# A batch's MLP products moved one step behind its norm in a software-pipelined transformer kernel

## The chip, the cores and the metric

One core of a Trainium2 chip. The metric is the device time of one execution in microseconds (us); the kernel before has a median of 1107.33 us over 3 runs (1102.65 to 1107.39).

## The reference, cut to what matters

x has 4 batches of 512 tokens and 128 features. Three blocks run one after the other: a two-layer transformer ("ffn") on the normalised x with half its result added, a causal attention with 16 heads of 8, and the same two-layer transformer with the same weights again.

```
x = x + 0.5 * ffn(layernorm(x))          # block 0: layers L = 0, 1
x = x + attention(layernorm(x))
x = x + 0.5 * ffn(layernorm(x))          # block 1: layers L = 2, 3

# one layer of ffn; shift_token moves the upper 64 features one token on
qkv = shift_token(x) @ wqkv              # 8 heads of 64
q, k = l2norm(q) * qs, l2norm(k) * ks, rotated
o = local_attention(q, k, v)             # windows of 64 tokens, with the one before
x = x + o @ wo
h = layernorm(shift_token(x)) * lg + lb
a, g = split(h @ w1 + b1)                # 2 x 341
x = x + (a * gelu(g)) @ w2 + b2
```

## The kernel before

Everything stays in SBUF: x and the layers' streams y and z lie transposed, features on the 128 partitions, a batch's 512 tokens along the row. A layer goes over tiles of 128 tokens: batch b = 0 to 3 and tile j = 0 to 3, numbered n = 16 L + 4 b + j. The order of the work is written out by hand, one program for each engine, joined by counting semaphores.

A **step** (L, b, j) works on five tiles at once (`stages`, line 364): t0 is the tile of the step, t1 to t4 the ones one to four steps back. t0 gets its q, k, v products, the norms of its heads and `normalise` on DVE (line 1209, semaphore qn_done); t1 the rotation (POOL: sine product, line 1564, and sum, line 1577; DVE: cosine product, line 1223, and sum, line 1234) and its transposes (line 597); t2 the scores on PE (lines 607, 620, 622), row maxima on DVE (line 1252), exponentials on ACT (line 998), and the scaling of the probabilities on POOL (line 1583); t3 the transposes of the probabilities (line 636) and the products with the values, P·V (line 651); t4 the projection with wo (line 659) and the residual on DVE (lines 1274, 1275), which writes z. SP copies values across the window's edge (lines 531, 532).

When t4 is the last tile of a batch (`mlp_due`, j = 3), z of that batch, which is the one before the step's own, is complete, and the step also does the batch's **norm and MLP**. The norm is spread through the step: centre product (PE, line 666), copy hc (DVE, line 1282), squares (ACT, line 1040), mean product (PE, line 671), logarithm and exponential (ACT, lines 1022, 1026), and the normalised tile hn (DVE, line 1287), which stands on DVE ahead of the sum of squares of t0. The **MLP's products** stand at the end of the step on every engine: on PE behind P·V three products for g into PSUM banks 3, 4 and 7 (line 686), three for a into banks 2, 0 and 1 (line 693), three with w2 into bank 5 (line 699); on ACT three gelus (line 1049), between a table load for the gelu and one back (line 1051); on DVE three products (line 1295), and the two sums that write y (lines 1299, 1301). The banks are those of the step's own scores, values, q, k and transposes, so the MLP waits for their evictions: exp_done, v_ready (bank 2), qn_done (banks 0 and 1), oev_done (bank 7). The transposes of the probabilities of the following step wait for y_ready, since they write bank 5.

On DVE a j = 0 step begins with the low part of its tile (line 1191); for j = 1 to 3 it is made in the step before.

Each layer runs batch 0 as straight code and batches 1 to 3 in a hardware loop of three trips, four steps each (`layers`). The pipeline runs on from one layer of a block to the next. Behind the second layer of a block come four **drain** steps, in which no new tile starts; between them stand pieces of what follows. In block 0 this is the norm and q, k, v of batch 0 of the attention, for which PE's first piece is the centre product of x (line 748) ahead of drain step 0; in block 1 it is the transposes of the finished x for the output (line 733) and their evictions (line 1140). Both need the halves: x += 0.5 y on DVE (`add_half`, lines 1406, 1408), which for batches 0, 1 and 2 stand ahead of drain step 0. An MLP runs at the end of the last live step (batch 2) and of drain step 3 (batch 3). Eight MLPs run in a block, 16 in all.

## Time and profile before

| | before |
|---|---|
| median of 3 runs | 1107.33 us (1102.65 to 1107.39) |
| profiled execution | 1108.2 us |
| its span | 1105.6 us |
| PE / DVE / ACT / POOL busy | 970.3 / 814.5 / 675.4 / 435.6 us |
| mean granted clock of TensorE | 0.943 |

The span is the profiled execution from its first to its last recorded instruction; the rows further down count from its start. PE is TensorE, DVE VectorE, ACT ScalarE, POOL GpSimd, SP SyncE. A granted clock of 1.00 is 2.4 GHz and 0.50 is 1.2 GHz. Busy shares are averages over stages with different limits, so they do not tell which engine sets the time of a stage. Ends of matmuls are modelled.

### The profile page before, as it was taken

The page shows a single profiled execution, that of the slowest core. Times are in us where ns is not written, and L with a number is a line of the kernel's source. Part 1 is how long each engine was busy: PE and PEld are TensorE (multiplying, and loading weights), DVE is VectorE, ACT ScalarE, POOL GpSimd, SP SyncE. Part 2 cuts the span into 40 slices and gives each one's busy share as a digit, 9 for nine tenths or more (in the row PEclk, how much of TensorE's full clock was granted, in tenths as well). Part 3 has the DMA queues.
Part 4 walks back from the last instruction along what each step waited for, and adds up shares of the span by engine and source line. Part 5 has one row for each costly group of instructions (what it writes and reads, how often), then busy time and mean ns, then how long its engine had stood idle before and what let it go on. Part 6 is the DMA issues. An engine that isn't in the chain of part 4 may idle for free. (4 is left out here: it accounts for less than half of the span.)

```text
span 1105.6 us, 23922 instructions
## 1 busy us (share of the span) xinstructions
PE 970.3 (88%) x8487; PEld 667.3 (60%) x8487; DVE 814.5 (74%) x1365; ACT 675.4 (61%) x1839; POOL 435.6 (39%) x355
## 2 busy tenths in 40 slices
PE   6778999989999986789999997789999999999966
PEld 3666667676676745245656553676766767676652
DVE  4788879797787873476867754887877978788752
ACT  3457677767766754334655464577677667777742
POOL 3455456354554632210100004573645436364510
PEclk8789999999999998769989899899999999999996
DMA  7001000010100100211202010010101001000110
GB/s 220 21 20 29 20 19 19 20 30 21 30 19 19 28 9 16 81 44 46 71 19 88 3 59 10 20 25 17 27 20 28 20 20 31 19 19 20 28 34 15
DMA packets 30476, 36.06 MB, mean 33 GB/s; under 512 B 5527, under 2 KB 21191, under 8 KB 30407
## 3 DMA queue, kind: packets, MB, share of 16 engines
q1 hardware_dynamic: 28935, 34.62, 12.0%
q8 instruction: 41, 0.67, 0.3%
q10 hardware_dynamic: 1152, 0.52, 0.2%
q14 instruction: 28, 0.23, 0.1%
q0 software_dynamic: 320, 0.01, 0.0%
HBM read 7.68 MB, written 1.05 MB: 8 GB/s over the span
## 5 line engine op out<-in xcount | busy, mean ns | idle before, releaser
L998 ACT ACTIVATE arena<-PS,arena 128x128 f32<-128x128 f32 x512 | 180.3, 378 | 146.4 <-DVE arena L1252 146.4
L1564 POOL TENSOR_TENSOR arena<-arena,sinT 128x512 f32<-128x512 f32 x128 | 187.5, 1486 | 187.3 <-DVE arena L1209 187.3
L1583 POOL TENSOR_TENSOR arena<-arena 128x1024 f32<-128x1024 f32 x64 | 121.4, 1897 | 71.2 <-DVE arena L1260 71.2
L620 PEld LDWEIGHTS PS<-arena 128*64 128x64 f32 x1024 | 112.3, 139 | 44.5 <-issue 40.2
L620 PE MATMUL PS<-arena 128*64 128x128 f32 x1024 | 126.4, 277 | 13.8 <-DVE arena L1244 12.2
L622 PE MATMUL PS<-arena 128*64 128x128 f32 x1024 | 127.7, 279 | 0.0
L1577 POOL TENSOR_TENSOR arena<-arena 128x256 f32<-128x256 f32 x64 | 70.0, 1094 | 145.0 <-DVE arena L1223 141.5
L622 PEld LDWEIGHTS PS<-arena 128*64 128x64 f32 x1024 | 112.2, 139 | 0.0
L998 ACT ACTIVATION_READ_ACCUMULATOR arena<-PS,arena 128x1 f32 x512 | 111.1, 217 | 0.0
L597 PE MATMUL PS<-C,arena 128*128 128x128 f32 x512 | 70.4, 282 | 37.2 <-POOL arena L1577 29.1
L578 PE MATMUL PS<-wqkv_s,h_in 128*128 128x512 f32 x192 | 90.0, 469 | 11.8 <-DVE h_in L1191 8.1
L597 PEld LDWEIGHTS PS<-C,arena 128*128 128x128 f32 x512 | 58.1, 145 | 65.1 <-POOL arena L1577 36.0
L1252 DVE TENSOR_REDUCE arena<-PS 128x4 f32<-128x512 f32 x128 | 84.1, 684 | 13.0 <-PE PS L622 11.6
L1209 DVE TENSOR_TENSOR arena<-PS,arena 128x1024 f32<-128x1024 f32 x64 | 78.3, 1223 | 18.9 <-ACT arena L970 18.8
L1123 ACT ACTIVATE arena<-PS 128x1024 f32<-128x1024 f32 x64 | 65.0, 1024 | 43.8 <-PE PS L816 43.5
L1223 DVE TENSOR_TENSOR arena<-arena,cosT 128x1024 f32<-128x1024 f32 x64 | 88.1, 1376 | 0.7
L800 PE MATMUL PS<-arena 72*128 72x128 bf16 (+3 forms) x256 | 73.9, 332 | 13.1 <-DVE arena L1468 4.1
L1197 DVE TENSOR_REDUCE arena<-arena 128x16 f32<-128x1024 f32 x64 | 76.3, 1192 | 9.4 <-ACT arena L952 9.4
L651 PE MATMUL PS<-arena 128*64 128x64 f32 x2048 | 73.7, 225 | 7.8 <-ACT arena L1008 2.8
L580 PE MATMUL PS<-wqkv_s,h_in 128*128 128x512 f32 x192 | 78.5, 409 | 0.0
L579 PE MATMUL PS<-wq_low,h_in 128*128 128x512 f32 x192 | 78.1, 407 | 0.0
L952 ACT ACTIVATE arena<-PS 128x1024 f32<-128x1024 f32 x64 | 66.9, 1045 | 18.4 <-PE PS L580 17.7
(154 smaller groups left out, 2169.9 us busy)
## 6 DMA issues: line engine op xcount, KB each, us to landing
arena<-arena SPq DMA_DIRECT2D x128, 128.0 KB, 2.3
arena<-nsq SPq DMA_DIRECT2D x72, 128.0 KB
arena<-in_L_ffn_wqkv_dram SPq DMA_DIRECT2D x4, 768.0 KB, 5.8
out_dram<-arena SPq DMA_DIRECT2D x4, 256.0 KB, 2.3
arena<-constants_dram SPq DMA_DIRECT2D x1, 768.0 KB, 6.8
arena<-arena SPq DMA_DIRECT2D x48, 4.0 KB, 1.7
w_s<-in_L_ffn_w_dram SPq DMA_DIRECT2D x1, 682.0 KB, 8.1
arena<-in_L_attn_x_dram ACTq DMA_DIRECT2D x8, 64.0 KB, 3.5
```

What stands on the lines that cost most here:

```text
L578: mm(out, hi, w_hi, start=True, stop=False)
L579: mm(out, hi, w_lo, start=False, stop=False)
L580: return mm(out, lo, w_hi, start=False, stop=True)
L597: last = tr(tr_ps[:, i * 128:(i + 1) * 128], qr[:, i * 128:(i + 1) * 128], ident)
L620: mm(o[0:64].rearrange("p (a c) -> p a c", a=2), qz[:, h, 0:64], split, start=False, stop=h % 4 == 3)
L622: last = mm(o[64:128], qz[:, h, 64:128], keys, start=False, stop=h % 4 == 3)
L998: last = A(p_s[:, k, h, :], sc_ps[:, h * 128:(h + 1) * 128], ACT.Exp, bias=nmax[:, k, h:h + 1], accum_out=den[:, k, h:h + 1])
L1209: V.tensor_tensor(qn.rearrange("p (g d) -> p g d", d=DH), qk_ps.rearrange("p (g d) -> p g d", d=DH), rn.rearrange("p (g o) -> p g o", o=1) ...
L1223: V.tensor_tensor(rc.rearrange("p (c h d) -> p c h d", c=2, h=HEADS), qn.rearrange("p (c h d) -> p c h d", c=2, h=HEADS), cosT[:, L % 2, j ...
L1252: V.reduce_max(nmax[:, k, h], PS[:, 3 + half, :].rearrange("p (h n) -> p h n", h=4), AX, negate=True).then_inc(max_done if half else maxlo ...
L1564: last = P.tensor_tensor(rs[:, 512 * c:512 * c + 512].rearrange("p (h a d) -> p h a d", h=HEADS, a=2), swapped, sinT[:, L % 2, j, c, :].re ...
L1583: P.tensor_tensor(p_s[:, k, :, :], p_s[:, k, :, :], rden[:, k, :].rearrange("p (h o) -> p h o", o=1).broadcast_to((128, HEADS, 128)), ALU. ...
```

## The change

The norm stays in the j = 3 step. The MLP's products, gelus and sums of the same batch go to the end of the next step, (L, b + 1, 0), on PE, ACT and DVE; there the batch's last tile is five tiles back (`behind`). Only in the drain's last step, j = 3, they still follow the norm of the same step. The waits inside the MLP are restated for the new place, and the transposes of the probabilities wait for y_ready at j = 1 in place of j = 0.

The loop changes on PE, ACT and DVE, not on POOL: batch 0 and step (1, 0) are straight code, the loop has two trips of the steps (b, 1), (b, 2), (b, 3), (b + 1, 0), and steps 1 to 3 of batch 3 are straight code again (`layer_steps`). In the drain the MLP of batch 2 now runs at the end of drain step 0. So DVE's halves of batches 0 and 1 stand ahead of drain step 0 and that of batch 2 ahead of step 1; PE's centre product in block 0 and the output transposes of batches 0 and 1 in block 1 go from ahead of step 0 (and 1) to ahead of step 1, and the evictions of these outputs ahead of step 2.

```diff
             return [(L, b, j) if live else None] + [tile(L, b, j, k) if live or j < k else None
                                                    for k in range(1, 5)]
 
+        def behind(L, b, j, live):
+
+            if j == 0:
+                return tile(L, b, j, 5)
+            return tile(L, b, j, 4) if j == 3 and not live else None
+
+        def layer_steps(engine, step, L, prologue=lambda j: None, first=lambda: None):
+
+            for j in range(4):
+                step(L, 0, j)
+                prologue(j)
+            first()
+            step(L, 1, 0)
+            with engine.Fori(1, BATCH - 1) as b:
+                for j in range(1, 4):
+                    step(L, b, j)
+                step(L, b + 1, 0)
+            for j in range(1, 4):
+                step(L, BATCH - 1, j)
+
         def windows(t, ahead):
 
             L, b, j = t
@@ -622,7 +642,7 @@
                         last = mm(o[64:128], qz[:, h, 64:128], keys, start=False, stop=h % 4 == 3)
                     last.then_inc(sc_done if c else sclo_done, 1)
 
-            def p_transposes(t, newer, behind):
+            def p_transposes(t, newer, older):
                 n = num(t)
                 pe.wait_ge(pn_done, n + 1)
                 if newer is not None:
@@ -630,8 +650,8 @@
                     pe.wait_ge(qzhi_done, m + 1)
                     pe.wait_ge(qzlo_done, m + 1)
                     pe.wait_ge(kt_done, m + 1)
-                if t[2] == 1 and behind is not None:
-                    pe.wait_ge(y_ready, y_after(behind[0], behind[1]))
+                if older is not None:
+                    pe.wait_ge(y_ready, y_after(older[0], older[1]))
                 for h in range(HEADS):
                     last = tr(tr_ps[:, h * 128:(h + 1) * 128], p_s[:, t[2] % 2, h, :], ident)
                 last.then_inc(pttr_done, 1)
@@ -670,30 +690,34 @@
                 pe.wait_ge(csq_done, q + 1)
                 mm(o_ps, mean, nsq[:, 0, :], start=True, stop=True).then_inc(var_done, 1)
 
-            def mlp(t, newest, live):
+            def mlp(t, L0, b0, j0, live):
 
 
                 L, b, _ = t
                 q, nq, l = norm_index(L, b), 4 * L + b, L % 2
                 g_ps, a_ps = (PS[:, 3, :], PS[:, 4, :], PS[:, 7, :]), (PS[:, 2, :], PS[:, 0, :], PS[:, 1, :])
+                newest = num((L0, b0, j0))
+                last_step = j0 == 3
+                if last_step:
+                    newest = num(t) + 1
                 pe.wait_ge(hn_done, q + 1)
                 for m in range(3):
                     if m == 0:
-                        pe.wait_ge(exp_done, newest - 1 if live else newest + 1)
-                    if m == 2 and live:
+                        pe.wait_ge(exp_done, newest if last_step else newest - 1)
+                    if m == 2 and not last_step:
                         pe.wait_ge(oev_done, newest - 2)
                     o = HID + HO[m]
                     mm(g_ps[m][0:HB[m]], w1_s[:, l, o:o + HB[m]], hn[:, :], start=True,
                        stop=True).then_inc(g_done, 1)
                 for m in range(3):
                     if m == 0:
-                        pe.wait_ge(v_ready, newest + 1)
+                        pe.wait_ge(v_ready, newest + 1 if live else newest)
                     if m == 1:
-                        pe.wait_ge(qn_done, newest + 1)
+                        pe.wait_ge(qn_done, newest + 1 if live else newest)
                     mm(a_ps[m][0:HB[m]], w1_s[:, l, HO[m]:HO[m] + HB[m]], hn[:, :], start=True,
                        stop=True).then_inc(a_done, 1)
                 for evicted in (qzhi_done, qzlo_done, kt_done):
-                    pe.wait_ge(evicted, newest if live else newest + 1)
+                    pe.wait_ge(evicted, newest)
                 for m in range(3):
                     pe.wait_ge(u_done, 3 * nq + m + 1)
                     last = mm(PS[:, 5, :], w2_s[0:HB[m], l, m, :], u_s[0:HB[m], m, :],
@@ -708,7 +732,7 @@
                 if t4 is not None:
                     project(t4)
                 if t3 is not None:
-                    p_transposes(t3, t2, tile(L, b, j, 5) if j == 0 else None)
+                    p_transposes(t3, t2, tile(L, b, j, 6) if j == 1 else None)
                 if t0 is not None:
                     q_product(t0)
                 if mlp_due:
@@ -723,8 +747,9 @@
                     pe.wait_ge(lnr_done, norm_index(t4[0], t4[1]) + 1)
                 if t3 is not None:
                     pv(t3)
-                if mlp_due:
-                    mlp(t4, num(t0 if live else t4), live)
+                t5 = behind(L, b, j, live)
+                if t5 is not None:
+                    mlp(t5, L, b, j, live)
 
             def output(b):
 
@@ -819,39 +844,35 @@
             def drain(block_no, j):
 
 
-                if j == 0:
-                    pe.wait_ge(qn_done, 32 * (block_no + 1))
-                    pe.wait_ge(v_ready, 32 * (block_no + 1))
                 if block_no == 0:
-                    for what in {0: ["centre"], 1: [], 2: ["variance"], 3: ["q", "k", "v"]}[j]:
+                    for what in {0: [], 1: ["centre"], 2: ["variance"], 3: ["q", "k", "v"]}[j]:
                         slot(what, 0)
                     if j == 3:
                         pe.wait_ge(m_f, 2)
                         pe.wait_ge(m_vp, 1)
                 else:
-                    if j < 3:
-                        output(j)
-                    else:
+                    for b in {0: [], 1: [0, 1], 2: [2], 3: []}[j]:
+                        output(b)
+                    if j == 3:
                         pe.wait_ge(out_sb, 3)
 
             def layers(block_no):
                 for L in (2 * block_no, 2 * block_no + 1):
-                    for j in range(4):
-                        base = block_no * SECOND_NORM
-                        if L % 2 == 0 and j == 0:
-                            pe.wait_ge(lnr_done, base + 3)
-                        step(L, 0, j)
+                    def prologue(j):
                         if L == 0 and j == 0:
                             weights()
                         if L == 0 and j == 1:
                             pe.wait_ge(folded, 1)
                             pe.wait_ge(masks_done, 1)
                             pe.wait_ge(rest_loaded, 16 * len(load_rest))
-                    if L == 0:
-                        pe.wait_ge(scaled, 2)
-                    with pe.Fori(1, BATCH) as b:
-                        for j in range(4):
-                            step(L, b, j)
+
+                    def first():
+                        if L == 0:
+                            pe.wait_ge(scaled, 2)
+
+                    if L % 2 == 0:
+                        pe.wait_ge(lnr_done, block_no * SECOND_NORM + 3)
+                    layer_steps(pe, step, L, prologue, first)
                 for j in range(4):
                     drain(block_no, j)
                     step(L, BATCH, j, live=False)
@@ -1074,8 +1095,9 @@
                 if t0 is not None:
                     norms_of_heads(t0)
                     v_evict(t0)
-                if mlp_due:
-                    mlp(t4)
+                t5 = behind(L, b, j, live)
+                if t5 is not None:
+                    mlp(t5)
 
             def slot(what, n):
                 bank = bank_of(what, n)
@@ -1132,8 +1154,9 @@
                         slot(what, 0)
                     if j == 3:
                         second_part(0)
-                elif j:
-                    output(j - 1)
+                else:
+                    for b in {0: [], 1: [], 2: [0, 1], 3: [2]}[j]:
+                        output(b)
 
             def output(b):
                 act.wait_ge(out_ps, b + 1)
@@ -1141,13 +1164,11 @@
 
             def layers(block_no):
                 for L in (2 * block_no, 2 * block_no + 1):
-                    for j in range(4):
-                        step(L, 0, j)
+                    def prologue(j):
                         if L == 0 and j == 1:
                             scale_w1()
-                    with act.Fori(1, BATCH) as b:
-                        for j in range(4):
-                            step(L, b, j)
+
+                    layer_steps(act, step, L, prologue)
                 for j in range(4):
                     drain(block_no, j)
                     step(L, BATCH, j, live=False)
@@ -1397,8 +1418,9 @@
                     if L == 0:
                         block_norm(L // 2 * SECOND_NORM + 2, 2)
                     block_norm(L // 2 * SECOND_NORM + 3, 3)
-                if mlp_due:
-                    mlp(t4)
+                t5 = behind(L, b, j, live)
+                if t5 is not None:
+                    mlp(t5)
 
             def add_half(b, k):
 
@@ -1475,9 +1497,8 @@
                 last.then_inc(m_max, 1)
 
             def drain(block_no, j):
-                if j == 0:
-                    for b in range(3):
-                        add_half(b, block_no)
+                for b in {0: [0, 1], 1: [2], 2: [], 3: []}[j]:
+                    add_half(b, block_no)
                 if block_no == 0 and j == 3:
                     for what in ("variance", "q", "k"):
                         slot(what, 0)
@@ -1485,19 +1506,19 @@
 
             def layers(block_no):
                 for L in (2 * block_no, 2 * block_no + 1):
-                    for j in range(4):
-                        step(L, 0, j)
+                    def prologue(j):
                         if L == 0 and j == 0:
                             weights()
                         if L == 0 and j == 1:
                             fold()
-                    if L == 0:
-                        tables(1)
-                        dve.wait_ge(rest_loaded, 16 * len(load_rest))
-                        split_w(1)
-                    with dve.Fori(1, BATCH) as b:
-                        for j in range(4):
-                            step(L, b, j)
+
+                    def first():
+                        if L == 0:
+                            tables(1)
+                            dve.wait_ge(rest_loaded, 16 * len(load_rest))
+                            split_w(1)
+
+                    layer_steps(dve, step, L, prologue, first)
                 for j in range(4):
                     drain(block_no, j)
                     step(L, BATCH, j, live=False)
```

## Rows read from the trace of the kernel before

**Rows 1.** The page, busy time of the engines over the span.

```profile
PE 970.3 (88%) x8487; PEld 667.3 (60%) x8487; DVE 814.5 (74%) x1365; ACT 675.4 (61%) x1839; POOL 435.6 (39%) x355
```

**Rows 2.** Stretches, qn to qn: us; busy PE, PEld, DVE, ACT, POOL; clock; DMA.

```profile
146.95:159.06 12.11, 11.54 (x85) 7.57 (x81) 9.20 (x14) 9.61 (x28) 5.37 (x5) 1.00 0.11 25
159.06:174.91 15.85, 15.39 (x137) 10.39 (x137) 12.26 (x21) 10.56 (x29) 5.38 (x5) 1.00 0.06 14
174.91:184.87 9.96, 9.07 (x111) 7.49 (x107) 8.83 (x14) 6.96 (x24) 7.23 (x5) 1.00 0.12 26
184.87:194.59 9.72, 8.56 (x101) 6.97 (x99) 8.77 (x15) 6.79 (x24) 7.14 (x5) 1.00 0.12 27
194.59:206.71 12.12, 11.54 (x85) 7.58 (x81) 9.20 (x14) 9.61 (x28) 5.38 (x5) 1.00 0.11 25
206.71:222.48 15.77, 15.22 (x136) 10.31 (x135) 12.31 (x20) 10.49 (x29) 5.37 (x5) 1.00 0.07 16
...
232.58:242.68 10.10, 8.72 (x104) 7.12 (x102) 9.81 (x14) 6.91 (x24) 5.38 (x5) 1.00 0.11 24
```

**Rows 3.** Time line of PE, MLP of batch 0: start, us, instruction.

```profile
154.83 1.15 PE L651 MATMUL PS<-arena 128*64 128x64 f32 x32 [0.18 <-ACT rstd L1022]
156.02 2.83 PE L686 MATMUL PS<-hn,w_s 128*114 128x512 f32 x6
161.26 2.82 PE L699 MATMUL PS<-arena,w_s 114*128 114x512 f32 x6
```

**Rows 4.** Time line of DVE, same place.

```profile
155.29 0.67 DVE L1287 TENSOR_TENSOR hn<-hc,rstd 128x512 f32<-128x512 f32 x1
165.66 0.29 DVE L1191 TENSOR_TENSOR h_in<-yT,h_in 128x128 fp32r<-128x128 f32 x1
```

**Rows 5.** Time line of PE, P·V of three steps without a norm.

```profile
181.46 1.15 PE L651 MATMUL PS<-arena 128*64 128x64 f32 x32
...
191.17 1.15 PE L651 MATMUL PS<-arena 128*64 128x64 f32 x32
...
238.98 1.15 PE L651 MATMUL PS<-arena 128*64 128x64 f32 x32
```

**Rows 6.** Time lines of DVE, PE and ACT, drain of block 1.

```profile
1044.23 1.23 DVE L1209 TENSOR_TENSOR arena<-PS,arena 128x1024 f32<-128x1024 f32 x1 [0.53 <-ACT arena L970]
...
1052.06 0.68 DVE L1406 SCALAR_TENSOR_TENSOR xT<-yT,xT 64x512 f32<-64x512 f32 x1
...
1056.31 1.29 DVE L1252 TENSOR_REDUCE arena<-PS 128x4 f32<-128x512 f32 x2
...
1061.67 1.15 PE L651 MATMUL PS<-arena 128*64 128x64 f32 x32
1062.75 0.66 PE L733 MATMUL PS<-C,xT 128*128 128x128 f32 x4
...
1065.64 0.37 ACT L998 ACTIVATE arena<-PS,arena 128x128 f32<-128x128 f32 x1 [1.67 <-DVE arena L1252]
```

**Rows 7.** Time lines of DVE, tables at the start, and of POOL beside them.

```profile
63.24 0.28 DVE L1318 TENSOR_TENSOR cosT<-arena,qks 128x128 f32<-128x128 f32 x1
...
63.72 1.36 DVE L1318 TENSOR_TENSOR cosT<-arena,qks 128x128 f32<-128x128 f32 x1
...
63.58 2.62 POOL L1564 TENSOR_TENSOR arena<-arena,sinT 128x512 f32<-128x512 f32 x2 [2.66 <-DVE arena L1209]
```

**Rows 8.** Drain of block 0, time lines, and one stretch with its clock.

```profile
397.76 1.23 DVE L1209 TENSOR_TENSOR arena<-PS,arena 128x1024 f32<-128x1024 f32 x1 [0.53 <-ACT arena L970]
...
407.13 2.05 PE L748 MATMUL PS<-xT,C 128*128 128x512 f32 x2 [3.12 <-DVE xT L1408]
...
420.37 0.37 ACT L998 ACTIVATE arena<-PS,arena 128x128 f32<-128x128 f32 x1 [0.53 <-DVE arena L1252]
...
407.10:410.50 3.40, 3.37 (x10) 1.35 (x12) 2.66 (x4) 0.00 (x0) 0.00 (x0) 0.50 0.00 0
```

**Rows 9.** Time line of PE, the last MLP.

```profile
1087.22 5.44 PE L686 MATMUL PS<-hn,w_s 128*114 128x512 f32 x6 [2.21 <-issue]
```

## The prediction

> **What bounds the kernel now.** The page comes first, to see where one limit could lie: PE is busy 88% of the span [rows 1]. That share is an average, so the next view is a table of stretches, one for each step of the layers. I cut it at the ends of `normalise` on DVE (line 1209, "qn" below), because POOL's sine product and the MLP's second product wait for it and the next step's row maxima stand behind it. Four steps of a batch take 12.11, 15.85, 9.96 and 9.72 us [rows 2], 47.64 in all, and later batches in the loops show the same. The first stretch ends in the j = 3 step, which carries the norm; the second holds the MLP, then the j = 0 step up to its qn. PE is busy 15.39 of the 15.85 us, but only 8.56 of the 9.72. So PE is the bound where the MLP stands, and a chain through POOL, PE, ACT and DVE is the bound elsewhere.
>
> The time lines of PE and DVE around one MLP show why. The P·V products (line 651) end at 155.98; the MLP's products start at 156.02 and run without a gap until 164.08, that is 8.06 us [rows 3]. The normalised tile hn is written by 155.96, no later than P·V ends, and qn of this step comes at 159.06 [rows 2, 4]. So **the MLP waits for nothing today**: not for hn, and not for qn, which comes while its first products run. That covers the lateness of the norm step: qn comes 3.08 us after P·V there, against 2.26 in an ordinary step (P·V ends at 182.61, qn 184.87) [rows 2, 5].
>
> **The change, part by part.**
>
> *What stays.* The centre and mean products, the copies and ACT's roots stay in the j = 3 step, ahead of its qn, and nothing there is reordered. Its 12.11 us stay. There are 16 MLPs before and after, each with its nine products, three gelus, two table loads, three products and two sums on DVE; none issues a DMA. SP's copies of the values go by v_ready and pv_done of the tiles, whose order does not change, and their data is needed three steps later; POOL's program is untouched. Both queues are passed at no cost.
>
> *What moves.* Per block of two layers eight MLPs run: six go from a j = 3 step to the j = 0 step behind it, the seventh into the first step of the drain, the eighth stays.
>
> *The j = 3 step and the next, with no MLP between.* Scores of the j = 0 step can start when k is evicted, so at qn they are done; DVE has the low part (0.29 us [rows 4]) and the maxima. From there I take an ordinary step. Three of them give the distance from qn to the end of P·V: 182.61 - 174.91 = 7.70, 192.32 - 184.87 = 7.45 and 240.13 - 232.58 = 7.55 [rows 2, 5]. Two kinds are among them, by who gets through first, POOL's sine product or DVE's cosine product: in the first two POOL is busy 7.23 and 7.14 us and DVE 8.83 and 8.77, in the third POOL 5.38 and DVE 9.81, for the same work [rows 2]. With the low part ahead of it DVE's product will come 0.3 us later than today and find POOL's second one running, so I take the third kind, 7.55, with 7.45 and 8.0 (7.70 and the low part) as bounds.
>
> *The MLP in the j = 0 step.* Its inputs are there: hn since the step before; v and qn come within 2.55 us of P·V (242.68 against 240.13), while the first three products take 2.83 [rows 2, 3, 5]. It is again 8.06 us of solid PE. From the end of P·V in the step with the MLP to the next qn took 174.91 - 155.98 = 18.93 us. The low part at the head of the next step is gone from DVE (0.29), but this stretch is PE's own: it goes straight on through scores, projection, transposes and products. I count nothing for it, and 0.29 at best.
>
> *The wait that moves.* The transposes of the probabilities wait for y at j = 1 instead of j = 0. Ahead of them on PE stand scores and projection, under which DVE's two sums are done; if they were not, the tile's products and qn behind the transposes would be late by the rest of those sums.
>
> *Sum of a window* of steps 3, 0, 1, 2: 12.11 + 7.55 + 18.93 + 9.96 = 48.55, against 47.64: **+0.91 us**. In words: before, the late qn and the MLP overlap; after, the late qn is paid in full and the MLP covers only an ordinary tail. Where the following batch is the straight first one of the odd layer, the window was 12.12 + 15.77 + 10.10 + 10.10 = 48.09 (the step ahead of the last row takes as long as it) [rows 2], so +0.46. Ten windows of the first kind and two of the second: 9.1 + 0.9 = **+10.0 us**. With 7.45 and 0.29 gained it is +5.3; with 8.0, +15.4.
>
> *The peeled steps.* PE, ACT and DVE get more straight code and a loop of two trips. A straight and a looped step with an MLP take 15.77 and 15.85 [rows 2], so I price this at nothing; 0.1 us on each of 12 windows either way is its bound.
>
> *The drains.* In block 1 the MLP of batch 2 now follows P·V of the drain's first step. Count from qn at 1045.46 [rows 6]. DVE first does two halves of the residual, 4 x 0.68 = 2.7. They run while POOL does its sine pair. No row shows those two together; before, the halves came after POOL was done. The nearest row is at the start, where DVE's table products, with two operands in SBUF like the halves, met the same pair and one grew from 0.28 to 1.36 us [rows 7]. I take 1.08 us twice, once for each product of the pair, with 0 and 2.5 as bounds. Then from the row maxima to the end of P·V, 1062.82 - 1056.31 = 6.51; the MLP, 8.06; one more batch of output transposes, 0.66; and from these to the exponentials 1065.64 - 1062.75 = 2.89 [rows 6]. Sum 1068.4, against 1065.64: +2.8. Block 0: qn at 398.99, + 4.9 + 6.5 + 8.1; then the centre product, 1.03 at full clock, in the place of the 0.66 of transposes: 418.5 + 2.89 - 0.66 + 1.03 = 421.8 against 420.37, +1.4 [rows 8]. Together **+4.2**, and -0.1 without the stall.
>
> The Trainium skill ("SBUF — State Buffer", Who interferes with whom) calls the port pair that VectorE and GpSimd share an exclusive lock. By it a half with two SBUF inputs would block POOL or be blocked, as the table product was, and the sum stays at +14.2; were the halves outside that rule, it would be +9.9.
>
> *The clock.* In block 0 PE stood idle from some 404 to 407.13, and the next stretch was granted 0.50, that is 1.2 GHz, with the centre product at 2.05 us [rows 8]. In the new first drain step PE has some 7 us of nothing between two groups of transposes, so the moved MLP may start at 1.2 GHz. That of the last step did, with 5.44 us for its first part instead of 2.83 [rows 3, 9], 2.6 more. I leave this out of the point and in the range, for one or both drains.
>
> *Total:* 10.0 + 4.2 = 14.2 us. The profiled execution took 1108.2 us (span 1105.6), 0.9 above the median of 1107.3. 1108.2 + 14.2 - 0.9 = **1121.5 us**.
>
> **The rivals.**
>
> *A: the j = 0 step catches the lateness up.* The norm step leaves POOL idle and the scores done early; if the step behind it reached P·V 0.91 us sooner, the live windows would cost nothing and the drains remain: 1107.3 + 4.2 = 1111.5. For it: PE, ACT and POOL have slack there. Against it: POOL's sine product cannot start before qn, and in ordinary steps the chain from it gives 7.5 us by itself.
>
> *B: faster.* In the same place the whole surplus of the norm step (12.11 - 9.72 = 2.39) is recovered: each window gains 1.48, 12 of them 17.8, and with the drains the time is 1094. It turns from loss to gain where P·V ends less than 6.64 us after qn (7.55 - 0.91). No ordinary step of the rows is below 7.45.
>
> *C: drains and clock.* Both moved drain MLPs at 1.2 GHz (5.2) with the windows half-way to their upper bound (2.7) and some of the following drain steps slowed too: 1130 or a little over. For it: the clock fell in just such a light stretch [rows 8]. Against it: scores and projection of the same step stand ahead of the idle time, so that the new step is not all light.
>
> **How the numbers follow.** Forecast 0.67, A 0.13, B 0.08, C 0.12. The runs before differ by 4.7 us, so anything within 0.5% (5.5 us) counts as no change here. B is faster (0.08); A lies just inside the bound (0.13 same); forecast and C are slower, 0.79. The range goes from A to C, 1110 to 1131, and leaves out B and the ends.
>
> **What would show it.** Right: the stretches between qn are 12.1, then about 10.1, then about 16.4 with the MLP, then 10; P·V of the j = 0 step ends 7.5 to 7.7 us after qn; PE has no gap between P·V and the scores there; a window sums to 48.5. In the first drain step the halves on DVE are longer than 0.69 or the sine pair longer than 2.5. Wrong: P·V less than 7 us after qn in the j = 0 step; a gap inside the MLP's products; a norm step other than 12.1 us; a drain that ends no later than today.

## The result, and the profile after

| | before | after |
|---|---|---|
| median, same chip | 1107.36 us (1102.65 to 1111.24, 4 runs) | 1124.32 us (1123.49 to 1127.53, 4 runs) |
| profiled execution (span) | 1108.2 (1105.6) us | 1123.49 (1121.6) us |
| granted clock of TensorE | 0.943 | 0.946 |

The ratio is 1.0172, 95% [1.0135, 1.0208]: slower, by 17 us in the medians and 16.0 between the spans. On a second chip the same kernel took 1123.62 us against 1106.35, ratio 1.0137 [1.0093, 1.0181].

The page of the changed kernel, busy time of the engines, the line that answers to [rows 1]:

```profile
PE 961.9 (86%) x8487; PEld 669.2 (60%) x8487; DVE 829.6 (74%) x1365; ACT 674.1 (60%) x1839; POOL 424.7 (38%) x355
```

DVE does the same 1365 instructions and is busy 15.1 us longer, POOL the same 355 and is busy 10.9 us less. No instruction was added on either, so the two have changed who holds up whom.

The stretches between two qn, a table with the columns of [rows 2]. The first four lines are one clean window of layer 1 (qn is line 1230 here), the last two a place with a low clock:

```profile
295.79:308.06 12.27, 11.75 (x121) 8.93 (x118) 9.16 (x15) 8.89 (x27) 5.37 (x5) 1.00 0.10 22
308.06:317.92 9.86, 8.03 (x69) 5.80 (x68) 8.82 (x15) 7.54 (x25) 7.14 (x5) 1.00 0.11 25
317.92:334.37 16.45, 15.92 (x139) 10.71 (x139) 12.53 (x19) 10.57 (x29) 5.37 (x5) 1.00 0.07 16
334.37:344.47 10.10, 8.65 (x104) 7.09 (x101) 9.90 (x14) 6.79 (x24) 5.38 (x5) 1.00 0.13 29
...
160.83:171.35 10.52, 8.71 (x67) 6.35 (x66) 8.90 (x14) 7.64 (x25) 7.13 (x5) 0.84 0.10 21
171.35:188.67 17.32, 16.65 (x140) 11.15 (x140) 12.61 (x20) 10.52 (x29) 5.36 (x5) 1.00 0.08 18
```

The clean window sums to 48.68 us, 1.04 over the window in [rows 2]; 48.55 was predicted. The other two lines add 1.5 us to 9.86 + 16.45: 3.4 us of the first ran at 1.2 GHz (the stretch 167.40 to 170.80 was granted 0.51). Both executions have low-clock stretches in the first six steps of a block. Past these there are three such places in the live layers here (from 116.2, 167.4 and 870.6 us) and none before.

The moved MLP, time line of PE in the clean window:

```profile
314.50 1.15 PE L671 MATMUL PS<-arena 128*64 128x64 f32 x32
315.58 2.83 PE L710 MATMUL PS<-hn,w_s 128*114 128x512 f32 x6
318.25 2.74 PE L717 MATMUL PS<-hn,w_s 128*114 128x512 f32 x6
320.83 2.74 PE L723 MATMUL PS<-arena,w_s 114*128 114x512 f32 x6
```

P·V ends at 315.65, 7.59 us after qn, and the next qn comes 18.72 us behind it. The MLP is again without a gap.

The j = 0 step ahead of it (qn at 308.06): POOL's sine pair and DVE's cosine product, then PE's transposes behind their wait, which is the longest of the step:

```profile
308.29 3.51 POOL L1585 TENSOR_TENSOR arena<-arena,sinT 128x512 f32<-128x512 f32 x2 [4.16 <-DVE arena L1230]
309.38 1.26 DVE L1244 TENSOR_TENSOR arena<-arena,cosT 128x1024 f32<-128x1024 f32 x1
...
313.48 1.09 PE L617 MATMUL PS<-C,arena 128*128 128x128 f32 x8 [1.83 <-POOL arena L1598]
```

The first drain step of block 0, time lines of DVE, POOL, ACT and PE together, the lines that answer to [rows 8]:

```profile
406.34 0.67 DVE L1428 SCALAR_TENSOR_TENSOR xT<-yT,xT 64x512 f32<-64x512 f32 x1
406.51 3.30 POOL L1585 TENSOR_TENSOR arena<-arena,sinT 128x512 f32<-128x512 f32 x2 [1.54 <-DVE arena L1230]
407.03 1.66 DVE L1430 SCALAR_TENSOR_TENSOR xT<-yT,xT 64x512 f32<-64x512 f32 x1
408.72 1.63 DVE L1428 SCALAR_TENSOR_TENSOR xT<-yT,xT 64x512 f32<-64x512 f32 x1
410.37 0.69 DVE L1430 SCALAR_TENSOR_TENSOR xT<-yT,xT 64x512 f32<-64x512 f32 x1
411.09 1.29 DVE L1273 TENSOR_REDUCE arena<-PS 128x4 f32<-128x512 f32 x2
...
415.45 1.94 PE L617 MATMUL PS<-C,arena 128*128 128x128 f32 x8 [8.77 <-DVE arena L1255]
...
417.32 1.98 PE L671 MATMUL PS<-arena 128*64 128x64 f32 x32
...
419.23 3.22 PE L710 MATMUL PS<-hn,w_s 128*114 128x512 f32 x6
```

Two of the four halves take 1.66 and 1.63 us instead of 0.68, beside a sine pair of 3.30 instead of 2.51. PE then waits 8.77 us, and its transposes and P·V run at 1.2 GHz (1.94 and 1.98 us for 1.07 and 1.15); the stretch 409.80 to 420.00 was granted 0.50.

**Where the 16.0 us are**, between the marks of the two spans: live layers of block 0 (first qn to last) 369.66 to 377.63, +8.0; from there to the first qn of block 1, with the drain and the attention, 288.89 to 288.57, -0.3; live layers of block 1 357.57 to 364.70, +7.1; the tail behind them 60.17 to 61.92, +1.8; start -0.5. So the live layers carry 15.1. For the drains one execution of each kernel is a weak measure, since both of these parts vary by some us from one execution to the next. The six traces kept without the moved drain MLP (before, loops_only, loops_nudge, loops_nudge_more, before_op, live_only) have 286.3 to 288.9 us from the last qn of block 0 to the first of block 1 and 57.4 to 61.5 in the tail, means 287.2 and 59.7. The five with it and with the early halves (the changed kernel twice, changed_nudge, changed_op, drain_only) have 288.1 to 289.8 and 60.5 to 64.4, means 288.8 and 61.9. By these means the drains cost some 4 us, an estimate.

### The profile page after: what moved, and what is told of

The parts are those of the page before. It is cut to its first block and busy times, and to the rows that moved or that the text cites. A ratio compares the mean times of both kernels' runs of the same rounds, so it can differ in the third digit from the quotient of the medians.

```text
span 1121.6 us, 23692 instructions
## 1 busy us (share of the span) xinstructions
PE 961.9 (86%) x8487; PEld 669.2 (60%) x8487; DVE 829.6 (74%) x1365; ACT 674.1 (60%) x1839; POOL 424.7 (38%) x355
## 3 DMA queue, kind: packets, MB, share of 16 engines
HBM read 7.68 MB, written 1.05 MB: 8 GB/s over the span
## 5 line engine op out<-in xcount | busy, mean ns | idle before, releaser
L1585 POOL TENSOR_TENSOR arena<-arena,sinT 128x512 f32<-128x512 f32 x128 | 182.2, 1444 | 186.3 <-DVE arena L1230 186.3
L640 PEld LDWEIGHTS PS<-arena 128*64 128x64 f32 x1024 | 111.0, 138 | 52.0 <-issue 43.3
L617 PE MATMUL PS<-C,arena 128*128 128x128 f32 x512 | 73.4, 290 | 61.0 <-POOL arena L1598 36.9
L1598 POOL TENSOR_TENSOR arena<-arena 128x256 f32<-128x256 f32 x64 | 64.6, 1010 | 147.4 <-DVE arena L1244 144.7
L617 PEld LDWEIGHTS PS<-C,arena 128*128 128x128 f32 x512 | 61.1, 149 | 87.1 <-POOL arena L1598 65.0
L642 PEld LDWEIGHTS PS<-arena 128*64 128x64 f32 x1024 | 111.0, 138 | 0.0
L1244 DVE TENSOR_TENSOR arena<-arena,cosT 128x1024 f32<-128x1024 f32 x64 | 93.5, 1462 | 1.0
L1145 ACT ACTIVATE arena<-PS 128x1024 f32<-128x1024 f32 x64 | 64.9, 1023 | 44.1 <-PE PS L841 43.9
L671 PE MATMUL PS<-arena 128*64 128x64 f32 x2048 | 77.2, 231 | 8.2 <-ACT arena L1029 4.0
L671 PEld LDWEIGHTS PS<-arena 128*64 128x64 f32 x2048 | 68.4, 143 | 20.0 <-issue 11.3
L1000 ACT ACTIVATE arena<-PS 64x512 f32<-64x512 f32 x64 | 37.9, 593 | 66.8 <-PE PS L617 66.4
```

Source lines behind the costliest of these rows:

```text
L617: last = tr(tr_ps[:, i * 128:(i + 1) * 128], qr[:, i * 128:(i + 1) * 128], ident)
L640: mm(o[0:64].rearrange("p (a c) -> p a c", a=2), qz[:, h, 0:64], split, start=False, stop=h % 4 == 3)
L642: last = mm(o[64:128], qz[:, h, 64:128], keys, start=False, stop=h % 4 == 3)
L671: last = mm(o_ps[r:r + 64, c:c + 64], val[:, h * 64:(h + 1) * 64], pT[:, h, 64 * w:64 * w + 64], start=True, stop=True)
L1244: V.tensor_tensor(rc.rearrange("p (c h d) -> p c h d", c=2, h=HEADS), qn.rearrange("p (c h d) -> p c h d", c=2, h=HEADS), cosT[:, L % 2, j ...
L1585: last = P.tensor_tensor(rs[:, 512 * c:512 * c + 512].rearrange("p (h a d) -> p h a d", h=HEADS, a=2), swapped, sinT[:, L % 2, j, c, :].re ...
```

## The experiments

**One part alone: loops_only, live_only, drain_only.** The change has three parts: the new loop form, the MLPs of the live layers, the MLP of the drain with what goes round it. All three kernels have the new loop (`layer_steps`). loops_only leaves every MLP where it was:

```diff
-            if j == 0:
-                return tile(L, b, j, 5)
-            return tile(L, b, j, 4) if j == 3 and not live else None
+            if not live:
+                return tile(L, b, j, 4) if j == 3 else None
+            return tile(L, b, j, 4) if j == 3 else None
...
-                for b in {0: [0, 1], 1: [2], 2: [], 3: []}[j]:
+                for b in {0: [0, 1, 2], 1: [], 2: [], 3: []}[j]:
                     add_half(b, block_no)
```

(its centre product, output transposes and waits stand as before, too). live_only moves the six MLPs of each block that land in a live step, and drain_only the one that lands in the drain; `last` is the last live step of a block. First live_only, then drain_only, against the changed kernel:

```diff
-            return tile(L, b, j, 4) if j == 3 and not live else None
+            if not live:
+                return tile(L, b, j, 4) if j == 3 else None
+            if j == 0:
+                return tile(L, b, j, 5)
+            return tile(L, b, j, 4) if last else None
```

```diff
-            return tile(L, b, j, 4) if j == 3 and not live else None
+            if not live:
+                return tile(L, b, j, 5 if j == 0 else 4) if j in (0, 3) else None
+            return tile(L, b, j, 4) if j == 3 and not last else None
```

> Only the form of the loops is that of the change: batch 0 and step (1, 0) straight, two trips, three straight steps; every MLP stands where it stood before. The theory priced the peeled steps at nothing: 1107 us, within 2 us of the kernel before, each window of four steps at 47.6 to 48.1 us. Rival (the longer straight code costs time, by instruction supply or by the phase of the steps): 5 us or more above before, with stretches from qn to qn longer than before in the straight steps.

> The live MLPs moved, 12 of them, but that of batch 2 in the second layer of a block stays at the end of the last live step, and the drains are as before. Theory (the late qn of the norm step, covered by the MLP before, is paid in full): 12 windows at +1.0 us, about +12, so 1119 us, with P·V of a norm step at qn + 8.8 to 9.2 and no more than 7.6 after qn in the step behind it. Rival (most of the 17 us comes from the drains): 1107 to 1112 us.

> Only the MLP of batch 2 in the second layer of a block is moved, into drain step 0, with the halves and the pieces of the drain where the change has them. Theory (halves ahead of the drain step's maxima, stretched by POOL's sine pair, then the MLP behind P·V): +2 to +4 per block on the way to the exponentials of drain step 1, so 1112 to 1114 us. Rival (the drain has room for the MLP): 1107 us or less.

Measured, against the kernel before at 1100.88 us (13 runs on that chip): loops_only 1109.92, ratio 1.0080 [1.0056, 1.0105]; live_only 1120.0, 1.0182 [1.0136, 1.0229]; drain_only 1115.61, 1.0110 [1.0061, 1.0160]. **The loop form costs time by itself**, with every product in its old place. The same window of loops_only:

```profile
291.03:303.31 12.28, 11.82 (x90) 7.87 (x87) 9.17 (x15) 9.60 (x28) 5.37 (x5) 1.00 0.10 21
303.31:319.24 15.93, 15.32 (x137) 10.34 (x137) 12.27 (x21) 10.55 (x29) 5.37 (x5) 1.00 0.07 15
319.24:329.37 10.13, 8.70 (x105) 7.13 (x102) 9.93 (x14) 6.93 (x24) 5.37 (x5) 1.00 0.12 27
329.37:339.47 10.10, 8.65 (x104) 7.08 (x101) 9.90 (x14) 6.79 (x24) 5.37 (x5) 1.00 0.13 29
```

It sums to 48.44 where the kernel before has 47.64. In the last two stretches DVE is busy 1.1 us longer and POOL 1.8 less than in [rows 2] (9.93 for 8.83, 5.37 for 7.23): the third kind of step, of which the looped batches had none before. Which operation changed is seen on the time lines of DVE and POOL in one such step, first of the kernel before:

```profile
174.82 1.48 DVE L1252 TENSOR_REDUCE arena<-PS 128x4 f32<-128x512 f32 x2
174.99 3.60 POOL L1564 TENSOR_TENSOR arena<-arena,sinT 128x512 f32<-128x512 f32 x2 [2.00 <-DVE arena L1209]
...
176.22 1.22 DVE L1223 TENSOR_TENSOR arena<-arena,cosT 128x1024 f32<-128x1024 f32 x1
```

and of loops_only:

```profile
174.59 2.51 POOL L1598 TENSOR_TENSOR arena<-arena,sinT 128x512 f32<-128x512 f32 x2 [1.93 <-DVE arena L1243]
...
175.28 0.69 DVE L1286 TENSOR_REDUCE arena<-PS 128x4 f32<-128x512 f32 x1 [0.18 <-PE PS L652]
175.89 2.29 DVE L1257 TENSOR_TENSOR arena<-arena,cosT 128x1024 f32<-128x1024 f32 x1
```

Count from qn (174.91 and 174.51). Before, DVE's cosine product starts at +1.31, runs its 1.22 us undisturbed, and POOL's second sine product, due at +1.31 as well, waits for it (the pair takes 3.60). In loops_only it comes at +1.38, finds POOL's second product running, and takes 2.29. What it loses, DVE's later work loses, and the step is 10.1 instead of 9.7 to 9.96. **A race lost by 0.07 us** turns every window. Where the 0.07 comes from is seen only in part. On PE the MLP and the scores behind it stand at the same distance from the norm step's qn in both kernels, but DVE's first sum into y, in the step with the MLP, starts 5.06 us behind that qn before and 5.18 in loops_only (qn at 159.06 and 158.61):

```profile
164.12 0.74 DVE L1299 SCALAR_TENSOR_TENSOR yT<-PS,vecs,zT 64x512 f32 x1 [1.62 <-PE PS L699]
```

```profile
163.79 0.74 DVE L1333 SCALAR_TENSOR_TENSOR yT<-PS,vecs,zT 64x512 f32 x1 [1.74 <-PE PS L733]
```

In this window DVE stays 0.12 later up to the cosine product of the next step, while that step's qn is 0.05 later (15.90 for 15.85). Why DVE starts late there no run shows.

live_only has the windows of the changed kernel (12.28, 9.85, 16.45, 10.11) and three low-clock places; drain_only those of loops_only and no such place. Against loops_only on the same chip they cost 10 and 6 us. The two do not simply add to the change's total: with the 9 of the loops they would give 25 where 17 was measured. A median of four runs is uncertain by some 5 us here, and the kernel before itself had medians of 1107.36 and 1100.88 us in two groups of runs, so I use the medians for the signs and the traces for the sizes. live_only came out as expected (1119), drain_only a little above (1112 to 1114); the theory of loops_only, within 2 us of the kernel before, fell.

**The port order: loops_nudge, loops_nudge_more, changed_nudge.** If that race is the cause, a delay of POOL's second product must bring the old windows back, though it adds work. loops_nudge is loops_only with

```diff
                         .broadcast_to((128, HEADS, 2, 32)), ALU.mult)
+                    if c:
+                        P.memset(cc[:, 1:2], 0.0)
```

(one column, between the two products); loops_nudge_more clears 64 columns; changed_nudge is the changed kernel with the one column.

> As loops_only, with a memset of one column (some 0.1 us) between POOL's two sine products. Theory: the new loops cost their 6 to 9 us because POOL's second sine product now starts 0.05 us before DVE's cosine product and holds it up for a microsecond; pushed back by 0.1 us it comes second again, the ordinary stretches go from 10.10 back to 9.7 to 10.0 and the norm's from 12.28 to 12.12, 6 us less in all, within 3 us of the kernel before. Rival (longer straight code, supply of instructions): the extra operation changes nothing or costs, and the kernel stays 6 to 10 us above before.

> The changed kernel with the same memset. Theory of the order at the shared port: the steps j = 2 go from 10.10 to 9.7 and the norm steps from 12.28 to 12.1, so 12 times 0.55 us, 5 to 7 us less than the changed kernel. The step j = 0 keeps its 9.86, as its cosine product stands behind the low part. Rival: no change.

> As loops_nudge with a wider memset (64 columns, some 0.15 us) between POOL's sine products. The narrow one turned the order at the port in the looped steps (10.10 to 9.83) and not in the straight ones (10.14). Theory: with 0.05 to 0.1 us more all ordinary stretches behind an MLP come to 9.8 to 9.9 and the kernel to within 0.3% of the kernel before. Rival (straight steps are slow for another reason, such as their instructions): the straight steps stay at 10.1 or more.

loops_nudge took 1109.62 us against 1106.35, 1.0035 [1.0006, 1.0063]: only some steps go from 10.10 to 9.83. changed_nudge took 1124.14, 1.0150 [1.0109, 1.0191], no better than the changed kernel beside it: the delay was long enough in five of its windows only (last stretch 9.79 to 9.84 instead of 10.10). loops_nudge_more took 1105.11 against 1104.11, 1.0003 [0.9967, 1.0039]: the cost of the loops is gone, to within 0.4%. Three of its stretches and, in the last of them, DVE and POOL:

```profile
300.64:316.54 15.90, 15.31 (x136) 10.31 (x136) 12.24 (x21) 10.55 (x29) 5.45 (x6) 1.00 0.07 16
316.54:326.65 10.11, 9.22 (x113) 7.62 (x109) 8.93 (x15) 6.93 (x24) 7.30 (x6) 1.00 0.12 26
326.65:336.36 9.71, 8.49 (x100) 6.91 (x97) 8.76 (x15) 6.78 (x24) 7.13 (x6) 1.00 0.12 26
```

```profile
327.76 1.32 DVE L1257 TENSOR_TENSOR arena<-arena,cosT 128x1024 f32<-128x1024 f32 x1
327.94 0.15 POOL L1604 MEMSET cc<- 128x64 f32 x1
328.04 2.19 POOL L1598 TENSOR_TENSOR arena<-arena,sinT 128x512 f32<-128x512 f32 x1
```

DVE's product goes first again (1.32 us), POOL's second one takes 2.19, and the step 9.71. The stretch ahead of it shows how close the race is, DVE at +1.39 and POOL at +1.40 from its qn:

```profile
317.93 1.22 DVE L1257 TENSOR_TENSOR arena<-arena,cosT 128x1024 f32<-128x1024 f32 x1
317.94 2.35 POOL L1598 TENSOR_TENSOR arena<-arena,sinT 128x512 f32<-128x512 f32 x1
```

The clear of one column moved POOL's second product from +1.31 to +1.35 only, and a DVE product at +1.38 still lost. The window sums to 47.91 (with 12.19 for the norm stretch), 0.53 below loops_only and 0.27 above the kernel before, since the step ahead of the last still takes 10.11. The straight steps change as well (10.10 to 9.87 and 9.71), so it is not straight code as such that was slow, which was the rival. The Trainium skill ("SBUF — State Buffer", Who interferes with whom) calls the port pair that VectorE and GpSimd share an exclusive lock. The rows agree: DVE's product, coming second in loops_only, is 1.07 us longer (2.29 for 1.22), where 1.21 us of POOL's were left.

**Is the lateness covered? before_op, changed_op.** The prediction let the MLP cover the norm step's late qn. The test is more lateness: one product of 0.67 us on DVE behind hn, in each norm step of the live layers, in either kernel.

```diff
                     mlp_norm(t4)
+                    if live:
+                        V.tensor_tensor(nsq[:, 3, :], hc[:, :], rstd[:, 0, :], ALU.mult)
```

> The kernel before with one more product on DVE, a copy of the one that makes hn (0.67 us, its result unused), right behind hn in the 14 live norm steps: qn comes 0.67 us later, hn does not. Theory (the MLP covers the lateness of qn in its step): the norm stretch grows from 12.12 to 12.8 and the next shrinks from 15.86 to 15.2, 0 to 1 us in all. Rival (qn is on the path there too): both stretches together +0.67, 14 times, +9 us.

> The changed kernel with the same extra product at the same place. Theory (the lateness of qn is paid in full where no MLP follows): the norm stretch from 12.28 to 12.95, the next unchanged at 9.85, 14 times 0.67, +9 us of the live layers. Rival (slack in the j = 0 step takes it up): the next stretch shrinks by what the norm's grew.

before_op took 1115.2 us in its one run, its span 1113.3, 7.7 over that of the kernel before. Its norm stretch grew from 12.12 to 12.72 and the next stayed at 15.85: all of the 0.6 was paid. So **the MLP had no cover left to give**, and that theory fell. (The span grew by 7.7 us, the live layers by 11.2: 14 times 0.6 is 8.4, and in five windows the order at the port changed as well, which gave stretches of 10.1 instead of 9.96 and 9.72.) The reason stands in the weight loads (queue PEld). Two rows of the kernel before, first weights of g's and of a's products, and one of the changed kernel, an a load without a wait:

```profile
156.02 0.27 PEld L686 LDWEIGHTS PS<-hn,w_s 128*114 128x114 f32 x2 [0.18 <-DVE hn L1287]
...
158.38 0.49 PEld L693 LDWEIGHTS PS<-hn,w_s 128*114 128x114 f32 x2 [0.37 <-ACT arena L960]
```

```profile
317.82 0.18 PEld L717 LDWEIGHTS PS<-hn,w_s 128*114 128x114 f32 x1 [0.25 <-issue]
```

The MLP of before_op, and its first a load:

```profile
106.39 2.83 PE L686 MATMUL PS<-hn,w_s 128*114 128x512 f32 x6
109.35 2.83 PE L693 MATMUL PS<-hn,w_s 128*114 128x512 f32 x6
112.21 2.85 PE L699 MATMUL PS<-arena,w_s 114*128 114x512 f32 x6
```

```profile
109.35 0.28 PEld L693 LDWEIGHTS PS<-hn,w_s 128*114 128x114 f32 x2 [0.97 <-ACT arena L960]
```

Already before, the load of a's first weights waits for ACT's eviction of the values (line 960, 157.73 + 0.60), 0.37 us idle where the loads around it show 0.25, and g's first load waits 0.18 for hn. That eviction hangs on DVE's sum of squares, behind the norm, and the gelu's table load stands behind it on ACT. So there was no slack, and the MLP was already held up a little: it ended 8.10 us after P·V there, and 7.92 in the changed kernel, where hn and the evictions come early. With qn 0.6 later a gap opens between g's and a's products, and the MLP ends at 115.06, 8.72 us after P·V (106.34). In both kernels it ends 5.0 us after qn, in every window at full clock (5.0 to 5.1).

changed_op took 1136.83 us in its one run. Its norm stretches grew by 0.6 too and the next one stayed at 9.85 where the clock was full, but eight places fell to 1.2 GHz, against three. Here is one of the three of the changed kernel itself, in the j = 0 step: PE is busy 1.23 of the 3.00 us from 113.00 to 116.00 and then runs 3.4 us at 0.52; before, the MLP's 8 us of solid products stood in that place:

```profile
113.00:116.00 3.00, 1.23 (x6) 0.66 (x4) 2.32 (x6) 2.78 (x10) 2.87 (x2) 1.00 0.00 0
116.10:119.50 3.40, 3.40 (x40) 3.07 (x40) 2.90 (x5) 1.19 (x2) 2.13 (x2) 0.52 0.02 5
```

The light stretch is the wait of PE for POOL's rotation in the j = 0 step, which has no MLP ahead of it now. It is 1.8 to 1.9 us long in all 12 windows of the five traces that have the live MLPs moved and the norm as it was (the changed kernel twice, live_only, changed_nudge, halves_late), and three or four of the 12 fell. With the extra product it is 2.4 to 2.5 us, and eight fell. In the other eight traces no wait of PE in these windows is longer than 1.05 us, and none fell. That is a correlation over 14 traces; changed_op alone lengthened the wait on purpose, in one execution.

**The drain: halves_late.** The changed kernel with DVE's halves behind its work in the drain step instead of ahead of it:

```diff
+                if not live:
+                    for h in {0: [0, 1], 1: [2], 2: [], 3: []}[j]:
+                        add_half(h, L // 2)
...
-                for b in {0: [0, 1], 1: [2], 2: [], 3: []}[j]:
-                    add_half(b, block_no)
```

> The changed kernel with the halves of batches 0 and 1 behind DVE's work of drain step 0, and that of batch 2 behind that of drain step 1, where DVE waits for PE. Theory (in the changed kernel the halves stand on the path of drain step 0 for 4.7 us in each block, of which the contention with the sine pair moves to the cosine product for 1 us): -3.6 us in each block, 7 in all, 1117 us. Rival (the halves fill a wait of DVE that something else ends, a transfer or PE): no gain, 1124 us.

1121.06 us against 1100.88, ratio 1.0188 [1.0145, 1.0231]: no gain in the total. In the trace the stall is gone. The first exponentials of the drain start 0.6 us after qn instead of 5.4, and those of the second drain step at +19.9 and +21.2 instead of +24.9 and +24.3. From the last qn of block 0 to the first of block 1 it is 283.58 instead of 288.57, but the tail only 61.08 instead of 61.92, and this execution has four low-clock places in its live layers instead of three. norm_spread below has the late halves too and took 288.71 from block to block, so the 5.0 us can't be put down to them. As a total this is inconclusive; that the halves held up the drain step is shown.

**What the move makes room for: norm_spread, norm_on_pool.** With the MLP a step later, hn is not needed before the next step. norm_spread, on the changed kernel, sends the mean product behind P·V, the logarithm and exponential behind the eviction of the values, and hn into the j = 0 step, and has the late halves and the one-column clear. Its core, on PE and DVE:

```diff
+                if mlp_due and live:
+                    pe.wait_ge(oev_done, num(t3) + 1)
+                    mlp_variance(t4)
...
+                if j == 0 and tile(L, b, j, 5) is not None:
+                    mlp_norm(tile(L, b, j, 5))
...
-                    mlp_norm(t4)
+                    if not live:
+                        mlp_norm(t4)
```

norm_on_pool gives hn to POOL instead, gives POOL the new loop, and clears 64 columns:

```diff
+                if j == 0 and tile(L, b, j, 5) is not None:
+                    t = tile(L, b, j, 5)
+                    pool.wait_ge(rstd_done, norm_index(t[0], t[1]) + 1)
+                    P.tensor_tensor(hn[:, :], hc[:, :], rstd[:, 0, :], ALU.mult).then_inc(hn_done, 1)
```

> The changed kernel with the norm taken off the way to qn, which only the move allows: mean product behind P·V of the norm step, ACT's logarithm and exponential behind the eviction of v, DVE's normalised tile in the step behind it; the halves behind DVE's work of the drain steps; and the memset. Theory (the lateness of the norm step is paid in full in the changed kernel): the norm step falls from 12.28 to 10.5 to 11 us, 12 to 14 times 1.4 us; with 5 us from the halves and 5 from the order at the port about 27 us less than the changed kernel, 1.5% under it at the least and perhaps below the kernel before. Rival (the lateness is hidden after all, PE's own products set the norm step): the norm step stays above 12 us.

> norm_spread, with hn made by POOL instead of DVE, in its gap between the sum of q and the scaling of the probabilities in the j = 0 step, POOL's loop in the new form, and the wider memset. Theory (norm_spread moved 1.03 us of the norm onto DVE's path in the j = 0 step, 9.85 to 10.88; POOL has 1.2 us free there): the j = 0 stretch falls back to 9.9, a window from 47.9 to 46.9, 12 us under norm_spread and 1% under the kernel before. Rival (POOL's product holds the port or delays the probabilities): j = 0 stays at 10.5 or more, no gain.

norm_spread took 1107.88 us against 1106.35, 1.0003 [0.9974, 1.0032]: the whole cost of the change is gone. norm_on_pool took 1097.01 (1093.49 to 1099.19, 10 runs) against 1104.11, **0.9929 [0.9902, 0.9957], faster than both** by the ratios. Its window:

```profile
286.73:297.65 10.92, 9.43 (x88) 6.80 (x85) 8.68 (x15) 8.26 (x26) 5.46 (x6) 1.00 0.13 28
297.65:308.11 10.46, 10.46 (x100) 7.86 (x97) 9.59 (x14) 8.69 (x26) 7.38 (x7) 1.00 0.12 27
308.11:324.00 15.89, 15.36 (x137) 10.45 (x137) 12.44 (x19) 10.28 (x29) 5.46 (x6) 1.00 0.07 15
324.00:333.83 9.83, 8.96 (x108) 7.36 (x106) 8.88 (x14) 6.79 (x24) 7.26 (x6) 1.00 0.11 25
```

It sums to 47.10. The norm stretch is 10.92 instead of 12.28, the next 10.46 instead of 9.86, the MLP's 15.89 instead of 16.45. The expectation had 9.9 for the j = 0 stretch and 46.9 for the window, so 0.60 of the 1.02 us that the norm added to that stretch in norm_spread stayed. norm_spread has 10.88 for the norm stretch, as expected, but 10.88 for j = 0 as well, which was not foreseen, and it gained 16 us on the changed kernel instead of 27. Past the first six steps of a block neither kernel has a low-clock place in its live layers. How the gain divides between POOL's hn, the late halves and the longer clear was not tried apart.

changed_again is the changed kernel once more, on the second chip, with no edit:

> The changed kernel, unaltered, as the reference on the chip of these runs. 1.017 of the kernel before. Its live layers hold three or more stretches at half clock in j = 0 and j = 1 steps, where the kernel before and the one with only its loops changed have none.

It is the second chip's 1.0137 [1.0093, 1.0181] of the result, again with three low-clock places, as expected.

## Why the prediction was right, and where its steps were not

The time, 1121.5 us against 1124.32, and the sign were right. Its steps hold to different degrees, and that the time came out is in good part luck: the live move was priced 6 us too high (10.0 for 3.8), while 11 us of the loops and the clock in the live layers were not in the sum.

*The sum of a window* held (48.55 predicted, 48.68 measured; stretches 12.1, 10.1, 16.4, 10 predicted, 12.27, 9.86, 16.45, 10.10 measured), and so did P·V of the j = 0 step (7.55 and 7.59) and the order of operations. *What makes up its surplus* did not. The step that failed is "The peeled steps", priced at nothing with 0.1 us a window as its bound. The loop form costs 0.80 in this window, about 6.7 us over the live layers of the profiled execution (block 0 +2.9, block 1 +3.85). The order at the port was also put in the wrong step. I had taken the third kind, 7.55, for the j = 0 step, on account of the low part. But there DVE's cosine product comes at 1.32 us behind qn (309.38) and goes first, as POOL's first sine product starts only at 0.23 (308.29) and the pair takes 3.51: it is a step of the first kind (POOL 7.13 us busy, DVE 8.82), and that 7.59 came out is luck. The third kind stands in the last stretch, 10.10 for the 9.96 of the sum, and makes the norm stretch 12.27 instead of 12.11; loops_only has both without any move.

*The move itself* then adds 48.68 - 48.44 = 0.24 a window, some 3 to 4 us, and not 0.91. The reason given, that the MLP covered the late qn before and does not after, was wrong (next paragraph): the lateness was paid in both kernels. P·V to the next qn is 18.72 instead of 18.93, but that is not the low part's 0.29 ("at best"): the MLP itself ends 7.92 us after P·V instead of 8.10, and from its end to the next qn it is 10.80 for 10.83.

*"The MLP waits for nothing today"* was wrong by a hair that matters. It waited for hn and for the evictions, by 0.1 us or so each, and ended 5.0 us after qn however late qn was; before_op shows that what comes later at qn comes later at the next one too. The rows that say so were in the trace before, among the weight loads and not among the products.

*The clock* was put only in the drains, and in the range only. It fell there, but over transposes and P·V (1.7 us in block 0) and the first part of the MLP (0.4), not over the MLP as a whole. What I did not see is the live layers: three places of 1.5 us, some 4.6 us. With no MLP ahead of it PE waits 1.8 us in the j = 0 step, and behind that wait the clock fell.

*The drains.* The stall of the halves was sized well (2.16 predicted; 4.65 instead of 2.7 us for the four, 1.9 measured). The exponentials of the second drain step came later by 3.5 us in block 0 and 4.15 in block 1, for 1.4 and 2.8, mostly by the clock (1.7 and 0.4 in block 0; in block 1 transposes and P·V took 1.94 and 1.75 for 1.06 and 1.15, 1.5 more). Whether these delays last to the end is not settled. In the two profiled executions 3.4 are left at the last drain step of block 0 and nothing at the first qn of block 1, behind an attention whose PE was granted 0.91 instead of 0.89; of block 1's 4.15, 1.8 are left. By the means over the kept traces (above) the moved drains cost some 4 us, close to the 4.2.

So the sum of the profile is 6.7 (loops) + 3.8 (move) + 4.6 (clock) for the live layers, 15.1, and 0.9 for the rest, where the prediction had 10.0 and 4.2. The 3.8 is what the other two leave; 12 windows at 0.24 make 2.9 of it. Rival A's catching up did not happen. Rival B's turning point was never near: P·V did not come earlier than 7.5 us after qn in the j = 0 step of any version, norm_on_pool included (7.64). That one gets its time from the norm stretch, which I had held fixed.

## What to carry to other kernels

Price a change of loop form, or any shift of a tenth of a microsecond, where two engines meet at a shared port within that time: look in the rows for steps of two kinds with the same work, and ask which kind the new order makes. To see whether late work is covered, read the weight loads as well as the products, and add a short operation upstream: if the next stretch doesn't shrink, there is no cover. A move that costs time can still open room; here it was worth making only once the norm, no longer urgent, was taken off the path as well.

## What the runs showed of the hardware

A clear of 64 columns on POOL (0.15 us, in every step) made loops_only some 0.8% faster in its ratio, from 1.0080 to 1.0003, by deciding which of two products goes first. What counts is what stands behind the loser: with DVE as the loser the last step of the window takes 10.10 us, with POOL as the loser 9.71. And the clock fell to 1.2 GHz in the middle of dense layers, behind 3 us in which PE was busy for 1.23. It did so in some windows only, which differed in part from one execution to another: three or four of 12 where PE waited 1.8 to 1.9 us in the j = 0 step, eight of 12 where it waited 2.4 to 2.5, none where its longest wait was 1.05.
